# Three point buffers in seven PSUM banks instead of two buffers in six, in a deformable-convolution sampling stage

### What is the reference?

```python
# x: (8, 56, 56, 64); C = 64, G = 16 groups of 4 channels, P = 9 points (3 x 3)
def dcnv3(x, ...):
    xp = x @ inp_w.T + inp_b
    x1 = depthwise_conv3x3(x) + dw_b
    off = (x1 @ off_w.T + off_b).reshape(N, H, W, G, P, 2)
    m = softmax((x1 @ mask_w.T + mask_b).reshape(N, H, W, G, P))
    # every token samples P points of its group's 4 channels, at its own positions
    sampled = grid_sample_bilinear(img, 2.0 * (ref + grid + off) - 1.0)
    out = (sampled * m).sum(-1)
    return out @ out_w.T + out_b
y = x + dcnv3(layer_norm(x))
x = y + fc2(gelu(fc1(layer_norm(y))))
t = t + attention_over_64_channels(layer_norm(t))    # per token groups
t = t + mixture_of_8_experts_top2(layer_norm(t))
```

### Which lines change?

`t_ps` becomes 28 slots in seven banks, and tile n takes nine of them from 9 (n mod 3): three buffers, which share the third and the fifth bank. In front of the first point in a bank that a buffer shares with the next one TensorE waits until VectorE has read tile n - 2, then fills the rest of that bank with the next tile's first three or two points, and only then signals tile n. The first point of buffer 0 waits for tile n - 3. The ring is one bank. GpSimd's taps, two in each of the first 50 channel groups before, are two in each of the first 24 groups and one in each after that.

```diff
--- before.py
+++ after.py
@@ -55,6 +55,7 @@
 HG = GP // 2
 
 YC = RY * CG
+BANKS, SLOTS, BUFS = 7, 4, 3
 
 
 
@@ -264,8 +265,8 @@
         xn = x_in
         stat = sb("stat", [LTR, 4, 2, COLS])
 
-        t_ps = ps("t_ps", [128, 2, 12, 128])
-        ring = ps("ring", [128, 2, 512])
+        t_ps = ps("t_ps", [128, BANKS * SLOTS, 128])
+        ring = ps("ring", [128, 512])
 
 
         s_const = sem("const_loaded")
@@ -322,13 +323,17 @@
 
 
         pool_taps = [(half, k) for t in range(1, NBLK) for half in convs(t) for k in range(P)]
-        TAPS_PER_GROUP, FIRST_TAPS, EARLY_TAPS = 2, 2, 8
+        FIRST_TAPS, EARLY_TAPS, FAST_GROUPS = 2, 8, 24
+
+        def taps_before(u):
+
+            return EARLY_TAPS + u + min(u, FAST_GROUPS)
 
         def taps_until(t):
 
             return sum(P * len(convs(n)) for n in range(1, t + 1))
 
-        assert all(taps_until(t + 1) <= EARLY_TAPS + TAPS_PER_GROUP * (t * G + 5) for t in range(NBLK - 1))
+        assert all(taps_until(t + 1) <= taps_before(t * G + 5) for t in range(NBLK - 1))
 
 
         def at_half(t):
@@ -362,12 +367,30 @@
 
         def bank(t, *item):
             if t is None:
-                i, k = divmod(use(t, *item) % EARLY_BANKS, 3)
-                return t_ps[:, i, 4 * k:4 * (k + 1)].rearrange("q s y -> q (s y)")
-            return ring[:, use(t, *item) % 2]
+                k = use(t, *item) % EARLY_BANKS
+                return t_ps[:, SLOTS * k:SLOTS * (k + 1)].rearrange("q s y -> q (s y)")
+            return ring[:]
 
         def tile_number(t, g, l):
-            return G * sum(BLOCK_TILES[:t]) + g * tiles(t) + l
+            return G * sum(BLOCK_TILES[:t]) + (g * tiles(t) + l if t < NBLK else 0)
+
+        TILES = G * sum(BLOCK_TILES)
+
+        def tile_place(n):
+
+            for t in range(NBLK):
+                if n < tile_number(t + 1, 0, 0):
+                    g, l = divmod(n - tile_number(t, 0, 0), tiles(t))
+                    return t, g, l
+
+        def slot(n, p):
+
+            return n % BUFS * P + p
+
+        def ahead(n):
+
+            first = slot(n, P - 1) // SLOTS * SLOTS + SLOTS
+            return range(first - slot(n, P - 1) - 1 if n % BUFS + 1 < BUFS and n + 1 < TILES else 0)
 
         def share(t, l):
 
@@ -451,7 +474,7 @@
         def _(pe):
             def fill(n):
 
-                wait(pe, s_free, n - EARLY_BANKS + 1 if n < len(early_order) else n - 1)
+                wait(pe, s_free, n - EARLY_BANKS + 1 if n < len(early_order) else n)
 
             def rows(a):
 
@@ -504,20 +527,31 @@
                                             y_half[:, half * TB + l * m:half * TB + l * m + m], ident[0:HG, 0:HG])
                 i.then_inc(s_fill, 1)
 
-            def tile(t, g, l):
-
-                n, m = tile_number(t, g, l), tile_tokens(t)
-                pe.wait_ge(s_tf, n + 1)
-                for p in range(P):
-                    if l == 0 and p in (0, 3):
-                        pe.wait_ge(s_hx, 2 * (t * G + g) + p // 3 + 1)
-                    elif l == 0 and p == 6:
-                        pe.wait_ge(s_hxa, t * G + g + 1)
-                    first = p // 3 * 3 * TB + p % 3 * block_tokens(t) + l * m
-                    i = nc.tensor.matmul(t_ps[0:m, n % 2, p, 0:YC], hx[:, g % 2, first:first + m], tab[:, g * YC:(g + 1) * YC],
-                                         start=True, stop=True)
-                    if p == P - 1:
-                        i.then_inc(s_t, 1)
+            def point(n, p):
+
+                t, g, l = tile_place(n)
+                u, m = t * G + g, tile_tokens(t)
+                if l == 0 and p in (0, 3):
+                    pe.wait_ge(s_hx, 2 * u + p // 3 + 1)
+                elif l == 0 and p == 6:
+                    pe.wait_ge(s_hxa, u + 1)
+                first = p // 3 * 3 * TB + p % 3 * block_tokens(t) + l * m
+                return nc.tensor.matmul(t_ps[0:m, slot(n, p), 0:YC], hx[:, g % 2, first:first + m],
+                                        tab[:, g * YC:(g + 1) * YC], start=True, stop=True)
+
+            def tile(n):
+
+                for p in range(len(ahead(n - 1)) if n else 0, P):
+                    if p == 0 and n >= BUFS:
+                        pe.wait_ge(s_tf, n - BUFS + 3)
+                    elif n >= 2 and n % BUFS + 1 < BUFS and slot(n, p) // SLOTS == slot(n, P - 1) // SLOTS > slot(n, p - 1) // SLOTS:
+
+                        pe.wait_ge(s_tf, n - 2 + 3)
+                    i = point(n, p)
+
+                for p in ahead(n):
+                    i = point(n + 1, p)
+                i.then_inc(s_t, 1)
 
             pe.wait_ge(s_first, FIRST_CONSTS)
             for kind, k in early_order:
@@ -536,7 +570,7 @@
             for t in range(NBLK):
                 for g in range(G):
                     for l in range(tiles(t)):
-                        tile(t, g, l)
+                        tile(tile_number(t, g, l))
                         other = at_half(t).get(2 * g + share(t, l) // 2) if share(t, l) in (0, 2) else None
                         if other is None:
                             continue
@@ -857,7 +891,7 @@
 
                         dve.wait_ge(s_t, n + 1)
                         for ch in range(CG):
-                            tv = t_ps[0:m, n % 2, 0:P, 0:YC].rearrange("q s (y c) -> q s y c", c=CG)[:, :, :, ch]
+                            tv = t_ps[0:m, slot(n, 0):slot(n, P), 0:YC].rearrange("q s (y c) -> q s y c", c=CG)[:, :, :, ch]
                             i = V.tensor_tensor_reduce(out=tv, in0=tv, in1=hy[0:m, g % 2, l], scale=1.0, scalar=0.0,
                                                        op0=ALU.mult, op1=ALU.add, accum_out=acc[0:m, g % 2, l, ch:ch + 1])
                         i.then_inc(s_tf, 1)
@@ -990,8 +1024,7 @@
                     if u + 1 < GROUPS:
                         weights(u + 1, 0)
                         weights(u + 1, 1)
-                    first = EARLY_TAPS + u * TAPS_PER_GROUP
-                    for i in range(first, min(first + TAPS_PER_GROUP, len(pool_taps))):
+                    for i in range(taps_before(u), min(taps_before(u + 1), len(pool_taps))):
                         add_tap(i)
                     if t == 4 and g % 2 == 0 and g // 2 < NTB:
                         if g == 0:
```

### What does the profiler show before the change?

How to read it: one execution, slowest core, us unless ns; L and a number is a source line. 1 busy time by engine, 2 the same in 40 slices (tenths; PEclk the granted TensorE clock), 3 DMA queues, 4 the chain that set the end, 5 groups by cost and what they waited for, 6 DMA issues and landing times. The chain is left out here.

```text
span 1280.3 us, 26009 instructions; the slowest of 8 cores (1269.1 to 1280.3 us)
## 1 busy us (share of the span) xinstructions
PE 1169.4 (91%) x9169; PEld 975.7 (76%) x9169; DVE 1135.3 (89%) x4090; ACT 1034.7 (81%) x1090; POOL 722.1 (56%) x867
## 2 busy tenths in 40 slices
PE   5899899898999899899999999999988899988898
PEld 3788889888989899899998898999977533333444
DVE  7699999999999999999999999999978477888774
ACT  3899898898988898898998899999943477776565
POOL 2899988987889785455555555555544132331000
PEclk9999999999999999999999999999988599998798
DMA  1999899686898788787887579889930000000455
GB/s 39 217 236 247 237 249 251 212 235 210 235 242 242 211 236 234 225 236 214 246 230 226 188 212 250 217 241 236 233 80 3 1 1 1 1 1 2 134 195 165
DMA packets 67995, 226.31 MB, mean 177 GB/s; under 512 B 24193, under 2 KB 26331, under 8 KB 67859
## 3 DMA queue, kind: packets, MB, share of 16 engines
q1 hardware_dynamic: 67864, 224.64, 64.1%
HBM read 221.09 MB, written 3.53 MB: 175 GB/s over the span
## 5 line engine op out<-in xcount | busy, mean ns | idle before, releaser
L517 PE MATMUL t_ps<-tab,hx 112*124 112x116 f32 (+1 forms) x7200 | 826.9, 275 | 57.9 <-DVE acc L861 54.5
L517 PEld LDWEIGHTS t_ps<-tab,hx 112*124 112x124 f32 (+1 forms) x7200 | 806.7, 190 | 86.6 <-DVE acc L861 70.9
L861 DVE CUSTOM_DVE_ANT_0 t_ps<-t_ps,hy 124x261 f32<-124x261 f32 (+1 forms) x1600 | 635.5, 461 | 36.2 <-PE t_ps L517 34.7
L628 ACT ACTIVATE ab<-ab,hat_bias 112x1488 f32<-112x1488 f32 (+1 forms) x336 | 453.7, 1402 | 6.4 <-DMA ab<-px_dram 6.2
L904 POOL TENSOR_TENSOR dy<-iota_y,py 128x522 f32<-128x522 f32 x224 | 221.5, 989 | 256.5 <-DVE hx L813 256.0
L861 DVE DVE_READ_ACCUMULATOR2_ANT acc<- 124x1 f32 (+1 forms) x1600 | 222.6, 139 | 0.0
L813 DVE TENSOR_SCALAR hx<-ab 112x1488 f32<-112x1488 f32 (+1 forms) x224 | 210.2, 938 | 7.2 <-POOL hy L928 5.7
L928 POOL TENSOR_TENSOR hy<-dy,mask 128x522 f32<-128x522 f32 x224 | 213.1, 973 | 2.5 <-DVE hx L813 2.0
L618 ACT ACTIVATE dy<-dy 128x1044 f32<-128x1044 f32 (+1 forms) x112 | 109.3, 976 | 48.6 <-POOL dy L904 48.5
L636 ACT ACTIVATE hx<-ab 112x1488 f32<-112x1488 f32 (+1 forms) x112 | 146.5, 1308 | 0.0
L1467 ACT ACTIVATE e<-s_ps 128x1024 f32<-128x1024 f32 x98 | 95.0, 1021 | 39.8 <-PE s_ps L1222 39.8
(11 more groups left out here) (163 smaller groups left out, 854.4 us busy)
## 6 DMA issues: line engine op xcount, KB each, us to landing
ab<-px_dram SPq DMA_DIRECT2D x192, 651.0 KB, 7.5
ab<-px_dram SPq DMA_DIRECT2D x144, 504.0 KB, 8.0
gates<-g_dram SPq DMA_DIRECT2D x28, 512.0 KB, 6.7
px_dram<-px_raw SPq DMA_DIRECT2D x4, 279.0 KB
x_in<-in_x_dram SPq DMA_DIRECT2D x6, 128.0 KB, 9.2
s_in<-samp_dram SPq DMA_DIRECT2D x6, 128.0 KB, 10.0
out_dram<-o_sb SPq DMA_DIRECT2D x6, 128.0 KB, 6.3
px_dram<-px_raw SPq DMA_DIRECT2D x3, 216.0 KB
```

The lines of the kernel that those rows point to most:

```text
L517: i = nc.tensor.matmul(t_ps[0:m, n % 2, p, 0:YC], hx[:, g % 2, first:first + m], tab[:, g * YC:(g + 1) * YC], start=True, stop=True)
L628: nc.scalar.activation(v, v, ACT.Abs, bias=hat_bias[:, 0:1]).then_inc(s_ab, 1)
L861: i = V.tensor_tensor_reduce(out=tv, in0=tv, in1=hy[0:m, g % 2, l], scale=1.0, scalar=0.0, op0=ALU.mult, op1=ALU.add, accum_out=acc[0:m, g ...
```

### What were the times without the change?

| | |
|---|---|
| time, median of 3 runs | 1283.75 us (1282.81 to 1283.87) |
| span of the profiled execution, slowest core (core 0) | 1280.3 us |
| spans of the eight cores | 1269.1 to 1280.3 us |
| TensorE busy | 1169.4 us, 91% |
| VectorE busy | 1135.3 us, 89% |
| ScalarE busy | 1034.7 us, 81% |
| GpSimd busy | 722.1 us, 56% |
| the points' matmuls, `t_ps<-tab,hx` | 7200, 826.9 us busy |
| the reductions over `t_ps`, with their accumulator reads | 1600, 635.5 and 222.6 us busy |

### What was predicted before the run?

VectorE, with the largest load in the sampling stage, was taken as bound, its 32.6 us of waits the most to win. A lead absorbing 3.7 us in each of six blocks gave 22 us: 1262 from 1283.75, range 1250 to 1275.

### Faster or slower?

Faster: a run takes 1.4% less time than it did.

| | time, us | ratio to the kernel before | end of the stage, median of 8 cores |
|---|---|---|---|
| before | 1283.28 | | 949.2 |
| after | 1265.82 | 0.9857 (0.9839 to 0.9875) | 931.3 |

The change makes the kernel 17.5 us (1.4%) faster; 1262 was forecast. "End of the stage" is the start of the last `t_ps` reduction in the profiled execution of each core. It comes 17.9 us earlier, so the gain lies in the sampling stage.

A forecast was written before the change was run, and what follows sets the result against it.

The forecast's parts named there:

- VectorE's idle time ahead of the reductions is the most that can be won: Sampling stage: a third buffer can give at most VectorE's 32.6 us of idle time, 118 waits on TensorE.
- VectorE waits where position and mask matmuls take TensorE's place: Sampling stage, six blocks: eight stretches of 0.56 us, 4.5 us a block, most of the 5.4 us VectorE waits.
- a lead of one more tile is built in the other stretches and absorbs 3.7 of 5.4 us a block: Other stretches: TensorE's spare 0.27 us every two tiles builds about 2 us lead before positions and masks; 22 us.
- the late signal and the single ring bank cost nothing: Tile hand-over: signal 0.4 to 0.65 us later, hidden by a lead; ring read at 504.36, next filled at 507.46.
- the taps' spread moves nothing off the end: From 400 to 600 us: spreading taps gains nothing by itself, as GpSimd is busy only 125.80 us.
- little is won from 60 to 230 us: From 60 to 230 us: GpSimd is busy 155.80 of 170 us, the tap rate stays, little can be gained.
- The transfers: From 60 to 230 us, slower case: GpSimd and transfers, DMA share 0.95, become the bound; 1299 us; slower chance 0.07.

### Why was the prediction right on the time and wrong on the cause?

In what follows a plain group is one in which no engine works on positions or masks; an `hx` piece is the instruction in which VectorE makes a third of a group's x weights.

**The main cause.** The kernel became 17.5 us faster, 1283.3 to 1265.8 us, because the third point buffer lets TensorE be two tiles ahead of VectorE. That removes a wait of about 0.3 us that VectorE had once in most channel groups (94 of 112), ahead of the group's last tile in 93 of 125 cases. VectorE's waits on the points' matmuls fell from 32.6 us in 118 places to 12.2 us in 15. The three buffers with the taps in their old order (the buffers alone, below) gave 20.5 us, and with the limit of two tiles put back into their layout the waits were 82.6 us and the kernel took 1339.4 us. The spread taps took a part back.

**Where the time was won.** With the buffers alone the 53 plain groups of the stage became 7.1 us shorter, by the median of the cores, the 30 with position or mask matmuls of TensorE 4.6 us, and the 29 others in which VectorE works on positions or masks 7.9 us. In blocks 1 and 2, which are full of taps, the plain groups gave nothing.

**That VectorE's idle time ahead of the reductions is the most that can be won: not exceeded, but it is not the most.** It was put at 32.6 us; 20.4 us of it went. A listed wait of 0.29 us costs 0.44 us, since the accumulator read ahead of it, 0.14 us, then no longer runs beside the next instruction.

**That VectorE waits where position and mask matmuls take TensorE's place, at 0.56 us for each of eight stretches a block: wrong, and it is the step on which the sum rested.** Half of the waits, 17.3 of 34.7 us, were in groups without such work, and of these 0.5 us were left; in the groups with it 12.0 of 17.4 us stayed. With that work of TensorE cut nearly away, the two-buffer kernel still had 28.4 us of waits and took 1274.9 us, 8.0 less than before. The error was to see the wait in a position stretch and not to look into a plain group, where the same 0.29 us stood: TensorE busy 8.11 us of 8.42, VectorE without any other work in the group, and a wait on both sides.

**That a lead of one more tile is built in the other stretches and absorbs 3.7 of 5.4 us a block, 22 us in all: wrong in the mechanism, and the size is luck.** In blocks 1 to 3 the third buffer gained 10.3 us with TensorE's position and mask work in place and 6.5 us with it cut, so bridging it was worth 1.2 to 1.4 us a block and not 3.7; in blocks 5 and 6 it gained 6.5 and 6.6 us, so there it was worth nothing. The rest is the hand-over in every group: a plain group of three tiles went from 6.2 to 5.9 or 6.0 us. The forecast of 22 us is near the 20.5 us of the buffers alone, but nothing in its sum measured that.

**That the late signal and the single ring bank cost nothing: not contradicted in the kernel after, but neither is free.** With the lead in place VectorE waits in 15 places in all, and TensorE waits 0.4 us at most for ScalarE to read the ring. The late signal is hidden only by the lead. With the lead held at two tiles the kernel took 1339.4 us, 57 more than before, of which a part is tiles that are signalled 12 points after the wait, and a part TensorE's clock: each core then had 27 to 44 us of the stage at 1.2 GHz, and none before. With most of GpSimd's tap work cut, TensorE did wait for the one ring bank, 0.7 to 2.5 us in one group of block 0 on seven cores. No run changed the ring alone. Why points of the next tile must come ahead of the signal is in the Trainium skill, page "PSUM — Partial Sum Buffer", section "PSUM bank collisions raise a hardware error": a matmul's write and another engine's access must not meet in one bank. No run here shows what happens otherwise.

**That the taps' spread moves nothing off the end: missed by a few us, on the slow side.** Taken alone it made the kernel 0.19% slower (0.06% to 0.32%). A VectorE `hx` piece that starts while GpSimd is in a tap takes 1.27 us in place of 0.93, and the spread lets the taps meet it in blocks 3 and 4, which were nearly free of them. A plain group of block 3 takes 8.1 us with the buffers alone and 8.4 with the spread added. The `hx` pieces cost 217.9 us in all after, 210.2 before; 63 of them took over 1.15 us, 26 before.

**That little is won from 60 to 230 us: right, and GpSimd is the reason, but not by being nearly full.** Block 0 took 117.6 to 118.3 us on the eight cores before and 117.5 to 118.4 after. Its plain groups, but for two, had no wait of VectorE for TensorE to remove: both `hx` pieces ran into GpSimd's work, 1.20 and 1.37 us for 0.76, and filled VectorE. With the buffers alone blocks 1 and 2 gained 2.8 us each, and blocks 3 and 4 4.7 and 4.8. What holds the plain groups of four tiles is a loop of VectorE and GpSimd: GpSimd's `dy` and `hy` wait for VectorE's second `hx` piece, and VectorE's next first piece waits for that `hy` and then, where there is a tap, for the tap. After, the group's last reduction is over 0.44 us sooner; 0.26 us of it VectorE stands until `hy` is there, and 0.18 us are in a piece of 1.27 us for 1.09. The piece ends 8.50 us behind the group's first reduction both times, and a plain group stays at 8.4 us.

With the taps cut to four elements and three buffers the piece took 0.94 us and the same groups 8.1 us, blocks 1 and 2 137.2 and 137.8 us instead of 142.1 each, block 0 108.0 to 111.8 us on seven cores, and the kernel 1244.6 us instead of 1262.4. The piece still started 0.03 us behind `hy`, so the loop stayed on the path, and no run took it off. The transfers didn't stop the gain: they moved 246 GB/s from 60 to 230 us instead of 243. On the slowest core, whose block 0 took 116.4 us, they did weigh: there ScalarE waited 7.6 us in 10 places for them, and VectorE 4.9 us in 6 for ScalarE.

### What carries over to other kernels?

Where a producer and a consumer have nearly the same load, two buffers leave the hand-over of each tile on the path: look for short waits on both sides, in stretches with no other work, and multiply by the number of groups before explaining the one stretch that looks busy. A third buffer is then worth its space, even if a bank has to be shared. Before you count an idle time as won, ask what the engine runs into when it arrives earlier: here VectorE met, in the groups of four tiles, first a wait for GpSimd's `hy` and then a GpSimd instruction that held it, together for as long as it had come earlier. And compare the granted clock of each block before you compare two sums: two gains of 20.3 and 20.0 us looked the same here partly because the clock had fallen in a block of one of the four kernels.

### What did the runs show of the hardware that was not expected?

A VectorE `tensor_scalar` of 112 x 1488 floats, 0.93 us alone, took 1.27 us when it was issued 0.08 us after a GpSimd `tensor_tensor` of 0.56 us on 64 x 224. The `t_ps` reductions, which read one operand from PSUM, kept their mean of 460 and 461 ns with the taps at either place. A scheme with a lead held to two tiles lost 57 us with the same work, more than the whole idle time that it was to bring back. And TensorE's clock fell inside a stage in which it was over 90% busy: in no core of the kernel before between 50 and 925 us, but in every core of the kernel after, for 7 to 14 us, and for 27 to 44 us with the lead held to two tiles. In block 5, where TensorE had waited 1.45 us for VectorE on every core, it fell on four of the eight cores, and the block took 107.8 to 109.5 us there instead of 106.2.
